# Computing the standard deviation one row tile ahead in the routing stage of a layernorm, attention and slot-routing kernel

**Trace summary.** One profiled execution on the slowest core, in us unless ns is written; L12 is line 12 of the kernel. 1 busy time (PEld: TensorE's weight loads), 2 busy tenths in 40 slices (PEclk: granted clock), 3 DMA queues, 4 the chain that ended last, 5 costly groups with the idle time before them and its releaser, 6 DMA issues. The chain is left out here.

```text
span 2397.4 us, 18810 instructions; the slowest of 8 cores (2367.8 to 2397.4 us)
## 1 busy us (share of the span) xinstructions
PE 1220.2 (51%) x6220; PEld 571.0 (24%) x6308; DVE 534.0 (22%) x1213; ACT 502.8 (21%) x748; POOL 122.3 (5%) x139
## 2 busy tenths in 40 slices
PE   0143544544434321824825726630098598597686
PEld 0022222222211100322312312220043243243232
DVE  0222233323200112233124223220400300300102
ACT  0145343344400100100200100100240430421421
POOL 1000000000010001000000000003101001001000
PEclk9976667777765555856957858865599699799798
DMA  9301011111047324332331341529908809619347
GB/s 178 72 35 71 36 71 71 45 61 70 1 77 128 55 44 75 84 67 61 97 75 40 97 79 49 107 56 146 171 1 82 164 1 106 141 18 108 85 42 99
DMA packets 341425, 183.65 MB, mean 77 GB/s; under 512 B 305171, under 2 KB 309396, under 8 KB 341332
## 3 DMA queue, kind: packets, MB, share of 16 engines
q0 software_dynamic: 182144, 72.72, 26.3%
q1 hardware_dynamic: 159188, 109.74, 16.1%
HBM read 204.81 MB, written 33.56 MB: 99 GB/s over the span
## 5 line engine op out<-in xcount | busy, mean ns | idle before, releaser
L682 PE MATMUL pM<-xnTs,w1ab 128*128 128x512 bf16 x496 | 143.1, 454 | 51.5 <-ACTq L191 51.3
L668 PE MATMUL pT<-cIDb,xnb 128*128 128x128 bf16 x256 | 32.0, 304 | 243.8 <-ACTq L191 156.3
L1925 DVE TENSOR_TENSOR y1t<-pTf,y1t 128x512 f32<-128x512 f32 x32 | 22.1, 692 | 524.1 <-PE pTf L2019 524.1
L1988 PE MATMUL pMa<-h2T,fcwb 128*128 128x512 bf16 x496 | 125.2, 393 | 21.2 <-ACTq L191 20.5
L2005 PE MATMUL pPa<-g1F,pjcb 128*128 128x512 bf16 x500 | 118.2, 394 | 14.7 <-DMA pjcb<-pjw 9.3
L1988 PE MATMUL pMb<-h2T,fcwb 128*128 128x512 bf16 x504 | 122.1, 384 | 0.4
L2005 PE MATMUL pPb<-g1F,pjcb 128*128 128x512 bf16 x504 | 117.2, 390 | 5.0 <-DMA pjcb<-pjw 4.5
L1588 ACT ACT_TABLE_LOAD x4 | 5.1, 1283 | 511.2 <-PE pBig L1541 511.2
L516 DVE BATCH_NORM_STATS2 ST<-xld 128x6 f32<-128x512 f32 x64 | 43.6, 681 | 282.3 <-ACTq L191 281.8
L1972 PE MATMUL pT0d<-cIDb,h2b 128*128 128x128 bf16 x128 | 16.3, 306 | 158.1 <-DVEq L191 97.1
L682 PEld LDWEIGHTS pM<-xnTs,w1ab 128*128 128x128 bf16 x512 | 56.3, 114 | 134.7 <-issue 100.5
(11 more groups left out here) (263 smaller groups left out, 1775.4 us busy)
## 6 DMA issues: line engine op xcount, KB each, us to landing
xld<-x8k SPq DMA_DIRECT2D x64, 512.0 KB, 5.3
pjcb<-pjw POOLq DMA_DIRECT2D x32, 1024.0 KB, 10.6
scr_qk<-tmb SPq DMA_DIRECT2D x16, 512.0 KB, 2.7
y1scr<-XN SPq DMA_DIRECT2D x4, 2048.0 KB, 6.9
fcwb<-fcw POOLq DMA_DIRECT2D x32, 256.0 KB, 19.4
y1t<-y1scr SPq DMA_DIRECT2D x4, 2048.0 KB, 10.7
xre<-x8k SPq DMA_DIRECT2D x16, 512.0 KB, 11.9
out<-xre SPq DMA_DIRECT2D x16, 512.0 KB, 3.9
```

Source lines behind the costliest of these rows:

```text
L668: i = t.transpose(dstb[:, cc * 128:(cc + 1) * 128], xb[:, cc * 128:(cc + 1) * 128], cIDb[:])
L682: i = t.matmul(dstp[:, 0:512], w1ab[:, cc * 512 + ch * 128: cc * 512 + (ch + 1) * 128], xnTs[:, cc * 512:(cc + 1) * 512], start=(cc == 0), ...
L1925: i = v.tensor_tensor(y1v(mt).rearrange("p (s w) -> p s w", s=4)[:, :, d * 128:(d + 1) * 128], pTf[:, :].rearrange("p (s w) -> p s w", s=4 ...
L1988: i = t.matmul(dstp[:, :], fcwb[:, m * 1024 + cc * 128: m * 1024 + (cc + 1) * 128], h2T[:, cc * 512:(cc + 1) * 512], start=(cc == 0), stop ...
```

**Timings so far.**

| what | value |
|---|---|
| median of 3 runs (lowest to highest) | 2396.34 us (2391.15 to 2402.85) |
| profiled execution, its own time | 2398.95 us |
| its span, slowest core | 2397.4 us |
| spans of the 8 cores | 2367.8 to 2397.4 us |
| busy, share of the span: PE, ACT, DVE | 51%, 21%, 22% |
| DMA, mean over the span | 77 GB/s |

**Task.**

```python
xn = _layernorm(x)                      # x: 2 x 8192 x 1024, eps 1e-5
s  = attn_block(xn)                     # linear attention, then a gelu MLP, with residuals
# slot router, on the same xn:
S = slot_init                           # 64 slots x 1024
ctx = concatenate([xn, mean(S)])
h = gelu(ctx @ w1 + b1)                 # 512 wide
route_logits = (h @ w2 + b2) / (abs(tau) + 0.1)          # 64 wide
topk_vals, topk_idx = top_k(route_logits, 8)
alpha = one_hot(topk_idx) weighted with softmax(topk_vals)
slot_input = einsum('bts,btd->bsd', alpha, xn)           # over all 8192 rows
...                                     # GRU step and attention of the slots
out = x + s * silu(einsum('bts,bsd->btd', alpha, slot_values) @ wo + bo)
```

**Modification.** ScalarE's square root for tile mt+1 is now issued in its list for tile mt, right behind the exponentials of mt-1 and ahead of the copies and the transposes' evictions; the one for tile 0 is issued ahead of the loop. The formulas that give the semaphore counts follow. VectorE's, TensorE's and the DMA lists have the same order as before.

```diff
--- before.py
+++ after.py
@@ -438,14 +438,16 @@
                 own_f = lambda m: m < N_MT_OWN
                 VB = []; TB = []; AB = []
                 v_c = 1
-                t_c = a_c = 0
+                t_c = 0
+                a_c = 1
                 for m in range(N_MT):
                     VB.append(v_c); TB.append(t_c); AB.append(a_c)
                     v_c += ((1 if m + 1 < N_MT else 0) + 4
                             + (2 if m >= 1 else 0))
                     t_c += 9 + (0 if m == 0 else
                                 1 + (1 if own_f(m - 1) else 0))
-                    a_c += (1 + (0 if m == 0 else 1)
+                    a_c += ((0 if m == 0 else 1)
+                            + (1 if m + 1 < N_MT else 0)
                             + (4 if own_f(m) else 0) + 9
                             + (1 if m >= 1 and own_f(m - 1) else 0))
                 VB.append(v_c); TB.append(t_c); AB.append(a_c)
@@ -474,11 +476,16 @@
                                   else TB[N_MT] + 1)
 
                 t_alphat = lambda m: pe0 + TB[m + 1] + 11
-                aoff = lambda m: (1 + (0 if m == 0 else 1)
+                aoff = lambda m: ((0 if m == 0 else 1)
+                                  + (1 if m + 1 < N_MT else 0)
                                   + (4 if own_f(m) else 0))
-                a_sqrt = lambda m: ac0 + AB[m] + 1
-                a_copy = lambda m, st: (ac0 + AB[m] + 1
-                                        + (0 if m == 0 else 1) + st + 1)
+                a_sqrt = lambda m: ac0 + (1 if m == 0 else
+                                          AB[m - 1]
+                                          + (0 if m == 1 else 1) + 1)
+                a_copy = lambda m, st: (ac0 + AB[m]
+                                        + (0 if m == 0 else 1)
+                                        + (1 if m + 1 < N_MT else 0)
+                                        + st + 1)
                 a_evac = lambda m, st: ac0 + AB[m] + aoff(m) + st + 1
                 a_gelu = lambda m, ch: ac0 + AB[m] + aoff(m) + 4 + ch + 1
                 a_log = lambda m: ac0 + AB[m] + aoff(m) + 9
@@ -733,11 +740,9 @@
                                     scale=SCAL[:, 5:6])
                             finv(a, sac, 'ac')
 
-                        for mt in range(N_MT):
-                            own = own_f(mt)
-                            par = mt % 2
-                            a.wait_ge(sdv, v_aggr(mt))
-                            pb = P_(mt); sd = SD_(mt)
+                        def emit_sqrt(m):
+                            a.wait_ge(sdv, v_aggr(m))
+                            pb = P_(m); sd = SD_(m)
                             i = a.activation(
                                 ST[:, sd:sd + 4],
                                 ST[:, pb + 1:pb + 9].rearrange(
@@ -745,8 +750,15 @@
                                     two=2)[:, :, 0:1].squeeze(2),
                                 AF.Sqrt, bias=SCAL[:, 7:8])
                             finv(a, sac, 'ac')
+
+                        emit_sqrt(0)
+                        for mt in range(N_MT):
+                            own = own_f(mt)
+                            par = mt % 2
                             if mt >= 1:
                                 emit_exp(mt - 1)
+                            if mt + 1 < N_MT:
+                                emit_sqrt(mt + 1)
                             if own:
                                 for st in range(4):
                                     a.wait_ge(sdv, v_apply(mt, st))
```

**Effect.** The edit saved 3.1% of the run time.

The changed kernel takes 2324.9 us (median of ten runs) against 2399.5 us before; the ratio of the undisturbed runs is 0.9693, 95% interval 0.9672 to 0.9715, that is 3.1% or about 74 us less. Runs in which one die ran at a lowered clock are left out of every ratio here, and where no ratio is given the single undisturbed times stand. The prediction was 2308 us, 2292 to 2332.

The account below looks back on a forecast made before the run. The prediction took the stage to be bound by one chain through all engines, none full. Savings of 39 + 6 + 21.8 + 9.7 + 15 = 91 us, less a few for late loads, gave 2308 us, range 2292 to 2332.

Parts of the forecast that it names:

- The 6.3 us that it counted: Hand-over between later tiles: TensorE idle 6.3 us from the last slot-input matmul to the apply, during square root and stats.
- 1.75 us a tile: ScalarE behind the exponentials: square root and table load, 1.28 + 0.30 us and about 0.15 of draining, again on the chain.
- Own tiles: Tiles 1 to 3: apply writes its own buffer and need not wait; about 10.9 us each for 2 and 3, 9.7 for 1.
- the two tiles behind them: Tiles 4 and 5, between own and later tiles: 7 and 8 us saved.
- tiles 6 to 14: Later tiles: apply starts 6.0 us earlier, less the moved square root; net 4.3 us each, 39 us.
- a changed clock: Smaller risk: a stretch of TensorE work runs at the lower clock after the changed idle times; no size or separate chance.
- a few microseconds taken off for late loads: First tiles of the stage: row loads landing late there reduce the saving by a few microseconds.
- the last tile: Tile 15: saves 6 us, as it has no square root to place.
- The danger that the row loads of the next tile: Row loads pace every tile at 36.2 us, kernel about 2425 us; no separate chance, 0.02 for slower overall.

**Why the prediction was right, and where its sum was too large.**

**The main cause.** Before the change VectorE waited for the square root of a tile, and only then took the next tile's stats, 5.4 us, and did the apply, with TensorE idle. (The prediction had ScalarE do the square root once the last slot-input matmul was done, at 363.37; its table load began at 362.11 behind the logits' eviction, beside these matmuls. The 6.3 us that it counted stand all the same.) The square root now comes one tile earlier, so the stats run under the previous tile's matmuls. From the last slot-input matmul to the apply it was 6.3 us and is 0.16 us. With the stats held back to the hand-over and all else changed, the kernel took 2395 to 2398 us, against 2400 to 2406 us for the kernel before on the same chip; with the stats alone moved forward and ScalarE's order as before, it took 0.971 of the time before, as near as can be told what the full change takes (0.969).

**The square root is moved, not removed.** The prediction charged 1.75 us a tile for it and its table load behind the exponentials. That was right: when it was put where ScalarE idles, behind the evictions, the stage became 26.7 us shorter, against 14 x 1.75 = 24.5 us, and the kernel took 0.957 of the time before. The Trainium skill, "ScalarE: Activation LUTs", section "What ACT_TABLE_LOAD costs", gives about 1283 ns for a load and about 1380 ns of drain with it. The trace agrees on the load (1.28 us), but shows no such drain: a load starts 0.13 us after the activation ahead of it has ended (354.93 to 355.06), and the exponentials start 1.30 us after their load does (351.06 to 352.36). An estimate from the page's figure would have charged 1.4 us more to each tile.

**Own tiles.** The prediction held that their apply, which writes a buffer of its own, would leave the chain too, for 10.9 us a tile, and 7 to 8 us in the two tiles behind them. Measured 11.3 and 10.7 us for tiles 2 and 3, 10.9 for tile 1 and 6.7 each for tiles 4 and 5. Together this part was 46.3 us against 46.5 forecast.

**The term that was too large: tiles 6 to 14.** 4.3 us each, 39 us, was forecast; it was 31.3 us. Five of the nine tiles save 4.4 us, which is the 6.1 us gained in the hand-over less the 1.75 us of the square root. In the other four TensorE's slot-input matmuls, at the upper clock in all these tiles before, run at the lower one (starts 0.41 to 0.43 us apart instead of 0.22), and the tile is about 2.1 us longer. The prediction named a changed clock only as a small risk and put no figure on it. This is 8 of the 15 us by which the forecast's terms (91.5 us together, which it wrote as 91) exceed the distances measured on core 2 (76.4 us). For the whole kernel it was 88 us forecast, after a few microseconds taken off for late loads, and 74 measured. When the stats were held back and the tiles were 34.1 us apart again, the slot-input matmuls of these tiles were fast again; so it comes with the new rhythm of the tiles. The length of a tile alone does not decide it: with only the stats moved forward, two cores passed tiles 6 to 9 at 28.6 to 28.8 us with fast slot-input matmuls, and the other six had slow ones in two of these four tiles. What in the rhythm does it was not settled. Keeping TensorE busy almost through its wait for ScalarE cured the slow start of the router's matmuls and shortened the stage by 24 us, but left some tiles with slow slot-input matmuls.

**The term that was wrong: the last tile.** Tile 15 was to save 6 us, because it has no square root to place. But it has no next tile either, so no stats stood ahead of its apply before, and there was next to nothing to save: in the trace before, the apply follows the square root at once, 0.7 us behind the last slot-input matmul (timeline, core 2).

```profile
637.11 0.17 PE L630 MATMUL pDE<-cCOL,alsc 128*64 128x1 bf16 x1
637.30 0.30 ACT L741 ACTIVATE ST<-ST,SCAL 128x4 f32<-128x4 f32 x1
637.98 3.62 DVE L543 TENSOR_SCALAR xnb<-xld,ST 128x1024 bf16<-128x1024 f32 x4
```

It is 1.2 us longer instead, as its square root, which it has like every other tile, now stands on the chain behind the exponentials of tile 13, where the forecast had none to place: 7.2 us of error, readable from the code.

**Late loads.** The danger that the row loads of the next tile, now needed earlier, would pace the tiles at 36 us did not come true. The stats wait at most 1.7 us for them in later tiles of the changed kernel (on core 2; 1.1 us on core 1), off the chain, since the apply then still has about 11 us or more to wait for TensorE. In the second tile of the stage they wait 8.9 us (core 1), and the apply ends 1.7 us before VectorE gets the logits. The few microseconds taken off for this were not needed; that they covered part of what the two terms above had missed was luck.

**What to carry to other kernels.**

When an engine that works in order waits for a short result and then does long work that does not need it, move the long work ahead of the wait, or make the short result earlier: both gave the same here, and the first is two swapped lines. Then look where the short step has gone: it is free only in a gap of its own engine, and there it was worth another 1.3% of the time. In a loop, read the first and the last turn by themselves before multiplying a saving by the number of turns.

**What the runs showed of the hardware that was not expected.**

Shortening a tile lowered the clock of work that had been fast. At 34.1 to 34.7 us a tile the slot-input matmuls of tiles 6 to 14 had the upper clock on all 8 cores; in the changed kernel they lose it in four of the nine tiles on every core, and the distances go 29.7, 31.8, 29.7, 31.8. The kernels with the stats alone moved forward and with the square root in ScalarE's gap show the same, less regularly: 28.2 and 29.9 us, 27.6 and 30.3 us.

The low clock under the router's matmuls follows idle time. With TensorE's wait for ScalarE filled in its first half and 4.9 us left idle the granted clock was at 0.50 behind it; with the waits cut to under 2 us it stayed at 1.00 through the router's matmuls, and the core's mean rose from 0.76 to 0.79. The Trainium skill, "TensorE: Matmul & The Clock Gate", section "Part 1: The HAM clock gate (the "warmup" mystery)", says that "the default state is throttled, and activity releases the throttle"; the rows of the router's matmuls agree, 0.50 in the first 4.1 us of them without the filling and 1.00 from the start with it. Why the clock falls in the midst of a busy stretch, under the slot-input matmuls, no run here shows.
